# Moving the rounding of hidden rows to GpSimd, the key copies to VectorE, and the turning of the rounded rows behind the third lot of probabilities

## The chip, the core and the metric

The kernel runs as one program on one core of a Trainium2 chip. The metric is the time of one execution on the device in microseconds (us), lower is better. A core has five engines with a queue of instructions each: TensorE (PE in the profile; its weight loads are PEld), VectorE (DVE), ScalarE (ACT), GpSimd (POOL) and SyncE (SP, which only issues transfers here). An engine runs its queue in order; engines meet only at semaphores, so a waiting instruction holds back all that stands behind it on its engine.

## What is computed

The reference is one transformer layer over 8 batches of 128 tokens of width 256, cut here to its parts:

```python
x = x + mixer(adapted(x))          # state-space mixer, LayerNorm inside, output projection
# for every batch of 16 sequences x 4 tokens, together 8 x 128 rows:
q, k, v = rms_rope(x @ Wq.T), rms_rope(x @ Wk.T), x @ Wv.T
o = softmax(mask(q @ keys(cache, k).T) / 16) @ values(cache, v) @ Wo.T
# feed-forward part, called bitlinear twice
def bitlinear(x, w):
    scale = 127 / max(|x|)         # one per row
    return (round(x * scale) / scale) @ (round(clip(w * rms)) / rms).T
x = x + bitlinear(gelu(bitlinear(o, w1)), w2)
```

The feed-forward part has 1024 hidden columns. A row of hidden values (one token, 1024 of them) is scaled by 127 over its largest magnitude and rounded, before it is multiplied by the second weight.

## The kernel before

The first 370 us hold the mixer and the projections to queries, keys and values. All of the change lies in the last 95 us, a software pipeline over the eight batches n = 0 to 7 (`B` is 8), in which each engine has its own list of steps, written out by hand as a loop over n. Nothing plans this order but the source. A loop of it works at several batches at once: the probabilities of batch n, the attention output and the first feed-forward product of n-1, the rounding and turning of the hidden rows of n-2, the second product and the result of n-3, and the scores of n+1 and keys of n+2.

The steps that matter here, with the lines of the profile:

- TensorE: `scores` (L1665) multiplies queries by keys of n+1. `ffn_output` (L1766) is the second feed-forward product. `attention_out` (L1707) is the output projection. `probabilities` (L1699) turns the 16 blocks of exponentials of a batch in four lots of four, q = 0 to 3, between two PSUM banks, so lot 2 waits until ScalarE has copied lot 0 out, and lot 3 until lot 1 is out. `rounded` (L1732) turns the eight blocks of rounded hidden rows of n-2 into PSUM bank 0. `ffn_input` (L1683) turns the rounded attention rows. `keys` (L1651) turns keys and queries of n+2, also into bank 0, and for n+2 of 4 and more waits until the turned hidden rows of n-2 have left that bank (semaphore `s_gte`). `hidden` (L1718) is the first feed-forward product of n-1. `weighted` (L1750) multiplies probabilities by values and by ones.
- VectorE: `weights_out` (L1325 to L1333) divides the attention sums; `quantised` (L1298 to L1308) finds a row's largest magnitude, its scale and its way back, and rounds; `hidden_quantised` calls it for 1024 hidden columns of n-2, `attention_quantised` for 256 attention columns of n-1; `turned_out` (L1355) moves the turned hidden rows of n-2 out of bank 0 and sets `s_gte`; `input_out` (L1362) does that for the attention rows; `finished` (L1370) writes the result of n-3; `masked` (L1283) adds the mask to the scores of n+1, one instruction for each of 8 heads, with the maximum, and L1294 makes the negated maxima `nb`.
- ScalarE: `probabilities_out` (L835) copies each lot of probabilities; a table is loaded and a one-element call made (L849); `keys_out` (L827) copies the keys and queries of n+2 from bank 0; the Gelu of n-1 (L862) reads what `hidden` wrote; the table of exponentials is loaded and eight exponentials of n+1 (L818) run.
- GpSimd issues the last indirect transfers (L612), which end at about 401 us, and then has nothing in its queue.

Of the kernel before, what the change touches and what calls it, by code (L numbers as in the profile page):

```python
# [21 lines left out]
ALU = mybir.AluOpType  # L22
ACT = mybir.ActivationFunctionType
AX = mybir.AxisListType

P = 128
B, T, DM = 8, 128, 256
# [13 lines left out]
AH, AG, HD = 8, 4, 32  # L41
# [10 lines left out]
LN_EPS, RMS_EPS, Q_EPS = 1e-5, 1e-6, 1e-5  # L52
# [4 lines left out]
WORD_MAGIC = MAGIC + 0x6600  # L57
# [38 lines left out]
def build(nc, d, out):  # L96
    ctx = ExitStack()
    with ctx:
# [6 lines left out]
        def sems(names):  # L105
            return [sem("s_" + name) for name in names.split()]
# [79 lines left out]
        s_dve = sem("s_dve")  # L186
# [22 lines left out]
        s_kt, s_kte, s_sc, s_max, s_nb, s_exp = sems("kt kte sc max nb exp")  # L209

        s_pt, s_pte, s_pv, s_o = sems("pt pte pv o")

        s_ao, s_xq, s_xt, s_xte = sems("ao xq xt xte")

        s_h, s_gelu, s_gq, s_gt, s_gte, s_f, s_fin = sems("h gelu gq gt gte f fin")
        s_out = [sem("s_out0"), sem("s_out1")]

        bank = ctx.enter_context(nc.psum_tensor("bank", [P, 8, 512], F32))
# [52 lines left out]
        kq = sb("kq", [P, 2, 512])  # L271
# [31 lines left out]
        amax = sb("amax", [P, 2, B])  # L303
        qscale = sb("qscale", [P, 2, B])
        back = sb("back", [P, 2, B])
        xq = [y_flat[:, 12288 + k * DM:12288 + (k + 1) * DM] for k in range(4)]
# [8 lines left out]
        irms = sb("irms", [P, 2])  # L315
# [3 lines left out]
        gq = (fbuf[:, 0:1024], y_flat[:, 10240:11264])  # L319
# [4 lines left out]
        hid = y_flat[:, 8192:10240].rearrange("p (s n) -> p s n", s=2)  # L324
# [104 lines left out]
        def _(pool):  # L429
# [191 lines left out]
            for n in range(B):  # L621
# [4 lines left out]
                if n in (2, 3):  # L626
                    query_products(QL + n)

        @block.scalar
        def _(act):  # L630

            for u in range(4):
                m, half = u % 2, u // 2
# [136 lines left out]
            for n in range(B):  # L770
# [17 lines left out]
                if n in (4, 5):  # L788
# [4 lines left out]
                                         scale=wrms[:, n - 4:n - 3]).then_inc(s_wq, 1)  # L793
# [27 lines left out]
            def keys_out(n):  # L821

                act.wait_ge(s_kt, n + 1)
                if n >= 2:
                    act.wait_ge(s_sc, 4 * n - 4)
                w = 2 * P if n < 2 else 4 * P
                nc.scalar.copy(kq[:, n % 2, 0:w], bank[:, 0, 0:w]).then_inc(s_kte, 1)  # L827
# [17 lines left out]
            for n in range(B + 1):  # L845
                if n < B:
                    probabilities_out(n, 0, 4)
                    if n:
                        nc.scalar.activation(std[:, 0:1], ones[:, 0:1], ACT.Gelu)  # L849
                else:  # L850
                    act.wait_ge(s_xt, B)
                    act.wait_ge(s_h, B - 2)
                    nc.scalar.activation(xqT[:, (B - 1) % 2, :, :].rearrange("p k n -> p (k n)"), bank[:, 7, 0:P].bitcast(F16),
                                         ACT.Identity, bias=magic[:, 2:3]).then_inc(s_xte, 1)
                if n + 2 < B:
                    keys_out(n + 2)
                if n:
                    m = n - 1
                    if m >= 2:
                        act.wait_ge(s_gq, m - 1)  # L860
                    act.wait_ge(s_h, m + 1)
                    nc.scalar.activation(hid[:, m % 2, :], bank[:, 5:7, :].rearrange("p a n -> p (a n)"),  # L862
                                         ACT.Gelu, scale=back[:, 0, m:m + 1]).then_inc(s_gelu, 1)
                if n + 1 < B:
                    exps(n + 1)
# [5 lines left out]
        def _(dve):  # L871
            step = Count()
# [380 lines left out]
            m = (B - 1) % 2  # L1253
# [18 lines left out]
            query_roots(QL + 3)  # L1272
            nc.vector.tensor_copy(ident16[:], ident).then_inc(s_qall, 1)

            def masked(n):

                s = n % 2
                if n >= 2:
                    dve.wait_ge(s_pt, 4 * n - 4)
                    dve.wait_ge(s_nb, n)  # L1280
                for h in range(AH):
                    dve.wait_ge(s_sc, 4 * n + h // 2 + 1)
                    nc.vector.tensor_tensor_reduce(  # L1283
                        out=nwt[:, s, h * NKEY:(h + 1) * NKEY], in0=bank[:, 1 + h // 2, (h % 2) * NKEY:(h % 2 + 1) * NKEY],
                        in1=maskb[:, n, :], scale=1.0, scalar=NEG, op0=ALU.add, op1=ALU.max,
                        accum_out=mx[:, s, h:h + 1]).then_inc(s_max, 1)
                    if n == 0 and h == AH // 2 - 1:
                        dve.wait_ge(s_max, AH // 2)
                        nc.vector.tensor_scalar(nb[:, 0, 0:AH // 2], mx[:, 0, 0:AH // 2], -SM_SCALE, None, ALU.mult).then_inc(s_nb, 1)
                dve.wait_ge(s_max, 8 * n + 8)  # L1290
                if n >= 2:
                    dve.wait_ge(s_exp, 8 * n - 8)
                h0 = 0 if n else AH // 2
                nc.vector.tensor_scalar(nb[:, s, h0:AH], mx[:, s, h0:AH], -SM_SCALE, None, ALU.mult).then_inc(s_nb, 1)  # L1294
# [17 lines left out]
            for n in range(B):  # L1312
                nc.vector.tensor_scalar(maskb[:, n, :], jm, thr[:, n:n + 1], NEG, ALU.is_lt, ALU.mult).then_inc(s_mask, 1)
            dve.wait_ge(s_mask, B)
            masked(0)
            rotate_queries(QL)
            query_scaled(QL + 2)
            query_scaled(QL + 3)
# [24 lines left out]
            def hidden_quantised(m):  # L1343

                dve.wait_ge(s_gelu, m + 1)
                if m >= 2:
                    dve.wait_ge(s_gt, m - 1)
                quantised(hid[:, m % 2, :], gq[m % 2], 1, m, s_gq)

            def turned_out(m):  # L1350

                dve.wait_ge(s_gt, m + 1)
                if m >= 2:
                    dve.wait_ge(s_f, m - 1)
                nc.vector.tensor_scalar(gqT[:, m % 2, :], turned_bank(m).bitcast(F16), HALF_MAGIC, None, ALU.subtract).then_inc(s_gte, 1)  # L1355
# [16 lines left out]

            for n in range(B):
                if n >= 2:
                    hidden_quantised(n - 2)
                if n:
                    attention_quantised(n - 1)
                if n >= 2:
                    turned_out(n - 2)
                if n:  # L1380
                    input_out(n - 1)
                if n >= 3:
                    finished(n - 3)
                if n + 1 < B:
                    masked(n + 1)
                if n == 0:
                    rotate_queries(QL + 1)
                if n == 1:
                    rotate_queries(QL + 2)
                    rotate_queries(QL + 3)  # L1390
                weights_out(n)
# [9 lines left out]
        def _(pe):  # L1401
# [284 lines left out]
            def probabilities(n, q0, q1):  # L1686

                for q in range(q0, q1):
                    pe.wait_ge(s_exp, 8 * n + 2 * q + 2)
                    if n == 0 and q < 2:  # L1690
                        pe.wait_ge(s_x1, B)
                        pe.wait_ge(s_x1l, B)
                        pe.wait_ge(s_qqn, q + 2)
                    else:
                        pe.wait_ge(s_pte, 4 * n + q - 1)
                        if q == 0 and n >= 2:
                            pe.wait_ge(s_gelu, n - 1)
                    for c in range(4 * q, 4 * q + 4):
                        last = nc.tensor.transpose(bank[:, 5 + q % 2, (c % 4) * P:(c % 4 + 1) * P],  # L1699
                                                   nwt[:, n % 2, c * P:(c + 1) * P], ident)  # L1700
                    last.then_inc(s_pt, 1)
# [20 lines left out]
            def rounded(m):  # L1722

                pe.wait_ge(s_gq, m + 1)
                if m < B - 1:
                    pe.wait_ge(s_kte, min(m + 4, B))
                    if m:
                        pe.wait_ge(s_gte, m)
                else:
                    pe.wait_ge(s_max, 8 * B)  # L1730
                for c in range(FFT):
                    last = nc.tensor.transpose(turned_bank(m)[:, c * 64:(c + 1) * 64].bitcast(F16),  # L1732
                                               low_half(gq[m % 2], c), ident16[:])
                last.then_inc(s_gt, 1)
# [36 lines left out]
            for n in range(B):  # L1771
                if n + 1 < B:
                    scores(n + 1)
                if n >= 3:
                    ffn_output(n - 3)
                if n:
                    attention_out(n - 1)
                probabilities(n, 0, 2)
                if n >= 2:
                    rounded(n - 2)  # L1780
                probabilities(n, 2, 3)
                if n:
                    ffn_input(n - 1)
                probabilities(n, 3, 4)
                if n + 2 < B:
                    keys(n + 2)
                if n == B - 1:
                    weighted(n)
                if n:
                    hidden(n - 1)  # L1790
                if n < B - 1:
                    weighted(n)
# [76 lines left out]
```

## Time and profile before

| | us |
|---|---|
| median of three runs | 476.71 (475.68 to 477.58) |
| profiled execution, its own time | 477.43 |
| span of its trace | 475.6 |
| a loop of the last stage, n = 3 to 5 | 10.04 |
| busy in the span: TensorE, VectorE, ScalarE, GpSimd | 448.4, 344.6, 240.1, 133.0 |

The span goes from the first to the last instruction; the profiled execution's own time is 1.8 us longer than its span. Rows of the timeline give start, duration, engine, line, operation and tiles; `x4` marks four merged instructions, of which the duration is the whole. Instructions overlap a little where one starts while the one before it still writes.

### The profile page before, as it was taken

What the parts mean: (1) busy time and instruction counts of PE and PEld (TensorE: products, weight loads), DVE (VectorE), ACT (ScalarE), POOL (GpSimd) and SP (SyncE); (2) the same over time, 40 slices, a digit from 0 to 9 for tenths busy, and PEclk for the clock granted to TensorE, in tenths of its full rate; (3) what the DMA queues carried; (4) which work ended last, traced back from release to release, by engine and by line L of the source; (5) the groups of instructions that cost most, each with busy time, mean ns of one, the idle gap of its engine ahead of it and who ended that gap; (6) DMA issues with size and microseconds to landing.
All of it is one profiled execution on the core that took longest, in us unless ns stands there. A gap on an engine that the chain in (4) does not pass through costs nothing.

```text
span 475.6 us, 9606 instructions
## 1 busy us (share of the span) xinstructions
PE 448.4 (94%) x3498; PEld 365.6 (77%) x3498; DVE 344.6 (72%) x719; ACT 240.1 (50%) x448; POOL 133.0 (28%) x146
## 2 busy tenths in 40 slices
PE   6999999999999999999999999999999898888874
PEld 2579889889889889789789798888898465565552
DVE  1598794986976867958949947855555667899866
ACT  1353454454544634635544625333154368999972
POOL 1775522503403303303304000335421485000000
PEclk9999999999999999999999999999999879999999
DMA  6667324313523522433431100801100101000000
GB/s 224 252 142 220 103 87 88 111 72 82 132 74 75 116 88 60 127 96 70 132 85 61 31 1 1 327 30 56 45 11 24 46 28 54 1 12 25 13 12 33
DMA packets 27050, 38.63 MB, mean 81 GB/s; under 512 B 3013, under 2 KB 22985, under 8 KB 26640
## 3 DMA queue, kind: packets, MB, share of 16 engines
q1 hardware_dynamic: 25616, 35.98, 26.0%
q0 software_dynamic: 1408, 2.33, 1.8%
q8 instruction: 14, 0.23, 0.2%
q14 instruction: 12, 0.10, 0.1%
HBM read 36.96 MB, written 2.23 MB: 82 GB/s over the span
## 4 chain that ended last, share of the span: by engine, by line
PE 82%; ACT 9%; DVE 3%; issue 3%; DMA 1%; SPq 1%; POOL 0%; DVEq 0%; ACTq 0%
PE bank L1545 12%; PE bank L1464 7%; PE bank L1444 7%; PE bank L1512 7%; PE bank L1446 6%; PE bank L1447 6%; PE bank L1479 5%; PE bank L1493 3%; PE bank L1491 3%; PE bank L1492 3%; PE bank L1480 3%; PE bank L1481 3%; PE bank L1503 3%; ACT nwt L818 3%; PE bank L1699 2%
## 5 line engine op out<-in xcount | busy, mean ns | idle before, releaser
L968 DVE TENSOR_TENSOR_SCAN dec<-dec,con 128x1024 f32<-128x1024 f32 x32 | 76.0, 2379 | 0.9 <-DMA dec<-dec_scratch 0.9
L649 ACT COPY bcT<-bank 128x512 f32<-128x512 f32 x64 | 37.5, 586 | 48.8 <-PE bank L1447 48.7
L1545 PE MATMUL bank<-woutT,y_T 128*128 128x257 f32 x256 | 58.0, 380 | 0.0
L686 ACT ACTIVATE sz<-bank 128x512 f32<-128x512 f32 x32 | 19.1, 598 | 73.9 <-PE bank L1481 70.5
L994 DVE TENSOR_TENSOR gT<-bank,dec 128x512 f32<-128x512 f32 x64 | 40.8, 679 | 20.9 <-PE bank L1464 20.6
L1545 PEld LDWEIGHTS bank<-woutT,y_T 128*128 128x128 f32 x256 | 47.9, 190 | 6.4
L1444 PE MATMUL bank<-h0hi,wbc_hi 128*128 128x512 f32 x128 | 52.4, 410 | 0.0
L1446 PE MATMUL bank<-h0lo,wbc_hi 128*128 128x512 f32 x128 | 50.0, 391 | 0.0
L1447 PE MATMUL bank<-h0hi,wbc_lo 128*128 128x512 f32 x128 | 50.0, 390 | 0.0
L1006 DVE TENSOR_TENSOR ysum<-bank,xd 128x512 f32<-128x512 f32 x32 | 22.1, 689 | 32.9 <-PE bank L1512 22.8
L550 POOL TENSOR_SCALAR woutT<-woutT,gam 128x256 f32<-128x256 f32 x16 | 14.8, 924 | 103.7 <-PE bank L1512 103.7
L1479 PE MATMUL bank<-h0hi,wxz_hi 128*128 128x256 f32 x128 | 39.5, 308 | 0.0
L1464 PE MATMUL bank<-bcT 64*128 64x128 f32 x512 | 37.2, 285 | 0.0
L1492 PE MATMUL bank<-wxz_lo,h0hi 128*128 128x256 f32 x128 | 36.2, 283 | 0.0
L1491 PE MATMUL bank<-wxz_hi,h0hi 128*128 128x256 f32 x128 | 36.2, 283 | 0.0
L1493 PE MATMUL bank<-wxz_hi,h0lo 128*128 128x256 f32 x128 | 36.2, 283 | 0.0
L1464 PEld LDWEIGHTS bank<-bcT 64*128 64x128 f32 x512 | 31.1, 187 | 6.6 <-issue 5.6
L1481 PE MATMUL bank<-h0hi,wxz_lo 128*128 128x256 f32 x128 | 36.1, 282 | 0.0
L1480 PE MATMUL bank<-h0lo,wxz_hi 128*128 128x256 f32 x128 | 36.1, 282 | 0.0
L1512 PE MATMUL bank<-gT,x_sb 128*64 128x128 f32 x512 | 35.0, 279 | 0.1
L1512 PEld LDWEIGHTS bank<-gT,x_sb 128*64 128x64 f32 x512 | 27.3, 136 | 5.5 <-issue 5.2
L1444 PEld LDWEIGHTS bank<-h0hi,wbc_hi 128*128 128x128 f32 x128 | 24.0, 187 | 9.5 <-ACT bcT L649 2.7
(254 smaller groups left out, 1004.5 us busy)
## 6 DMA issues: line engine op xcount, KB each, us to landing
dec<-dec_scratch SPq DMA_DIRECT2D x32, 512.0 KB, 5.3
wbc<-in_wbc SPq DMA_DIRECT2D x8, 512.0 KB, 6.3
wxz<-in_wxz SPq DMA_DIRECT2D x8, 512.0 KB, 3.5
woutT<-in_woutT SPq DMA_DIRECT2D x1, 2080.0 KB, 11.8
nwt<-in_w SPq DMA_DIRECT2D x2, 1024.0 KB, 8.8
x<-in_x SPq DMA_DIRECT2D x2, 512.0 KB, 4.8
newkv_scratch<-kvrow SPq DMA_DIRECT2D x8, 128.0 KB, 1.7
out_x<-y_T SPq DMA_DIRECT2D x8, 128.0 KB, 1.7
```

Of the source, the lines that this page charges most:

```text
L968: nc.vector.tensor_tensor_scan(of, of, eye, 0.0, ALU.mult, ALU.add).then_inc(s_scan, 1)
L1444: nc.tensor.matmul(bank[:, u % 2, :], wbc_hi[:, k, ms], h0hi[:, k, sl], start=k == 0, stop=False)
L1446: nc.tensor.matmul(bank[:, u % 2, :], wbc_hi[:, k, ms], h0lo[:, k, sl], start=False, stop=False)
L1447: last = nc.tensor.matmul(bank[:, u % 2, :], wbc_lo[:, k, ms], h0hi[:, k, sl], start=False, stop=k == KD - 1)
L1464: last = nc.tensor.matmul(bank[:, 2 + 2 * s + e, b * PT + i * T:b * PT + (i + 1) * T], bcT[rows, i, ts], bcT[rows, 2 + i, ts], start=True, ...
L1479: nc.tensor.matmul(to, wxz_hi[:, k, zs], h0hi[:, k, pair], start=k == 0, stop=False)
L1480: nc.tensor.matmul(to, wxz_hi[:, k, zs], h0lo[:, k, pair], start=False, stop=False)
L1491: nc.tensor.matmul(to, h0hi[:, k, ts], wxz_hi[:, k, 0:GW], start=k == 0, stop=False)
L1492: nc.tensor.matmul(to, h0hi[:, k, ts], wxz_lo[:, k, 0:GW], start=False, stop=False)
L1493: last = nc.tensor.matmul(to, h0lo[:, k, ts], wxz_hi[:, k, 0:GW], start=False, stop=k == KD - 1)
L1512: last = nc.tensor.matmul(bank[e * HP:(e + 1) * HP, 6, i * PT + b * T:i * PT + (b + 1) * T], x_sb[:, s, b * GW + h * HP:b * GW + (h + 1) * ...
L1545: last = nc.tensor.matmul(bank[:, 4 + n % 2, 0:DM + 1], y_T[:, c, n * T:(n + 1) * T], woutT[:, c, 0:DM + 1], start=c == 0, stop=c == FT - 1)
```

## The change

- `keys_out(n + 2)` leaves ScalarE's loop (the copies of keys 0 and 1 ahead of the loop stay). VectorE gets `keys_moved(n + 2)` as its last step but one, behind the second half of `masked`.
- `hidden_quantised` of the first six batches is split. VectorE keeps the maximum, the scale and the way back (`hidden_scale`); GpSimd does the scaling and rounding of 128x1024, when `s_scale` says that the scale is there.
- VectorE's order in a loop becomes: scale of hidden rows, attention rows rounded, `input_out`, `finished`, four heads of `masked`, `turned_out`, four heads of `masked`, `keys_moved`, `weights_out`.
- TensorE's order: `rounded(n - 2)` goes from behind lot 1 of the probabilities to behind lot 3, just ahead of `keys(n + 2)`.

The last two batches' hidden rows are rounded on VectorE as before.

```diff
@@ gpsimd, at its end
+            for m in range(B - 2):
+                pool.wait_ge(s_scale, m + 1)
+                pool.wait_ge(s_gelu, m + 1)
+                if m >= 2:
+                    pool.wait_ge(s_gt, m - 1)
+                nc.gpsimd.tensor_scalar(gq[m % 2], hid[:, m % 2, :], qscale[:, 1, m:m + 1], WORD_MAGIC, ALU.mult, ALU.add).then_inc(s_gq, 1)
@@ scalar
-                if n + 2 < B:
-                    keys_out(n + 2)
@@ vector
+            def keys_moved(n):
+
+                dve.wait_ge(s_kt, n + 1)
+                dve.wait_ge(s_sc, 4 * n - 4)
+                nc.vector.tensor_copy(kq[:, n % 2, :], bank[:, 0, :]).then_inc(s_kte, 1)
...
+            def hidden_scale(m):
+
+                dve.wait_ge(s_gelu, m + 1)
+                nc.vector.tensor_reduce(amax[:, 1, m:m + 1], hid[:, m % 2, :], AX.X, ALU.max, apply_absolute_value=True).then_inc(s_dve, 1)
+                dve.wait_ge(s_dve, step.next())
+                nc.vector.tensor_scalar(amax[:, 1, m:m + 1], amax[:, 1, m:m + 1], Q_EPS, 1.0 / 127.0, ALU.max,
+                                        ALU.mult).then_inc(s_dve, 1)
+                dve.wait_ge(s_dve, step.next())
+                nc.vector.reciprocal(qscale[:, 1, m:m + 1], amax[:, 1, m:m + 1]).then_inc(s_scale, 1)
+                nc.vector.tensor_tensor(back[:, 1, m:m + 1], amax[:, 1, m:m + 1], irms[:, 1:2], ALU.mult).then_inc(s_dve, 1)
+                step.next()
...
             for n in range(B):
                 if n >= 2:
-                    hidden_quantised(n - 2)
+                    hidden_scale(n - 2)
                 if n:
                     attention_quantised(n - 1)
-                if n >= 2:
-                    turned_out(n - 2)
-                if n:
                     input_out(n - 1)
                 if n >= 3:
                     finished(n - 3)
                 if n + 1 < B:
-                    masked(n + 1)
+                    masked(n + 1, 0, AH // 2)
+                if n >= 2:
+                    turned_out(n - 2)
+                if n + 1 < B:
+                    masked(n + 1, AH // 2, AH)
+                if n + 2 < B:
+                    keys_moved(n + 2)
@@ tensor
-                probabilities(n, 0, 2)
-                if n >= 2:
-                    rounded(n - 2)
-                probabilities(n, 2, 3)
+                probabilities(n, 0, 3)
                 if n:
                     ffn_input(n - 1)
                 probabilities(n, 3, 4)
+                if n >= 2:
+                    rounded(n - 2)
                 if n + 2 < B:
                     keys(n + 2)
```

## Rows read from the trace of the kernel before

**Rows 1.** Windows view: us; then busy us of each engine; granted clock, DMA

```profile
427.95:438.00 10.05, 8.82 (x97) 6.21 (x96) 9.18 (x35) 9.66 (x19) 0.00 (x0) 1.00 0.05 15
```

**Rows 2.** Timeline of ScalarE in loops n = 4 and 5

```profile
429.94 0.57 ACT L827 COPY kq<-bank 128x512 f32<-128x512 f32 x1
430.41 1.12 ACT L862 ACTIVATE y_T<-bank,back 128x1024 f32<-128x1024 f32 x1
...
436.05 1.04 ACT L835 COPY y_T<-bank 128x512 f32<-128x512 f32 x2
```

**Rows 3.** Timeline of TensorE in the same stretch

```profile
428.67 1.02 PE L1718 MATMUL bank<-w1q,y_T 128*128 128x512 bf16 x4 [0.32 <-ACT y_T L835]
...
434.22 1.03 PE L1707 MATMUL bank<-woT,y_T 128*128 128x256 f32 x4
435.08 1.04 PE L1699 MATMUL bank<-con,nwt 128*128 128x128 f32 x8
435.96 0.61 PE L1732 MATMUL bank<-ident,y_T 128*128 128x128 f16 x8
436.76 0.63 PE L1699 MATMUL bank<-con,nwt 128*128 128x128 f32 x4 [0.19 <-ACT y_T L835]
437.22 0.27 PE L1683 MATMUL bank<-ident,y_T 128*128 128x128 f16 x2
437.33 0.61 PE L1699 MATMUL bank<-con,nwt 128*128 128x128 f32 x4
437.78 0.27 PE L1651 MATMUL bank<-con,kv_old 128*128 128x128 f32 x1
...
438.71 1.02 PE L1718 MATMUL bank<-w1q,y_T 128*128 128x512 bf16 x4 [0.33 <-ACT y_T L835]
```

**Rows 4.** Timeline of VectorE in the same stretch

```profile
431.62 0.45 DVE L1325 STREAM_TRANSPOSE y_T<-bank 128x256 f32<-128x256 f32 x1 [0.49 <-PE bank L1750]
...
434.60 0.16 DVE L1303 RECIPROCAL qscale<-amax 128x1 f32<-128x1 f32 x1
...
434.85 0.75 DVE L1308 TENSOR_SCALAR y_T<-y_T,qscale 128x1024 f32<-128x1024 f32 x1
435.52 0.42 DVE L1298 TENSOR_REDUCE amax<-bank 128x1 f32<-128x256 f32 x1
...
436.41 0.48 DVE L1308 TENSOR_SCALAR y_T<-bank,qscale 128x256 f32<-128x256 f32 x1
436.81 0.68 DVE L1355 TENSOR_SCALAR y_T<-bank 128x1024 bf16<-128x1024 f16 x1
437.54 0.29 DVE L1362 TENSOR_SCALAR y_T<-bank 128x256 bf16<-128x256 f16 x1
...
438.14 0.41 DVE L1283 CUSTOM_DVE_ANT_0 nwt<-bank,y_T 128x256 f32<-128x256 f32 x1
...
439.51 0.42 DVE L1283 CUSTOM_DVE_ANT_0 nwt<-bank,y_T 128x256 f32<-128x256 f32 x1
```

**Rows 5.** GpSimd's groups by form: line, names, shapes, count, busy, mean ns, idle

```profile
L550 POOL TENSOR_SCALAR woutT<-woutT,gam 128x256 f32<-128x256 f32 x16 | 14.8, 924 | 103.7 <-PE bank L1512 103.7
```

**Rows 6.** Timelines of GpSimd and VectorE where they meet, in two places

```profile
79.75 1.97 POOL L531 TENSOR_SCALAR y_T<-y_T 128x576 f32<-128x576 f32 x1
80.13 2.74 DVE L968 TENSOR_TENSOR_SCAN dec<-dec,con 128x1024 f32<-128x1024 f32 x1
...
301.57 2.40 POOL L565 TENSOR_TENSOR x<-x,rows 128x1024 f32<-128x1024 f32 x1 [39.45 <-DMA x<-in_x]
```

**Rows 7.** Two lines of the program: duration ns min/median/max, first and last start

```profile
L968 DVE TENSOR_TENSOR_SCAN dec<-dec,con x32: 2265/2280/2830, 33.0 to 284.1; 128x1024 f32<-128x1024 f32 x32
...
L1111 DVE TENSOR_SCALAR rbuf<-rbuf x2: 227/1304/2381, 301.5 to 301.7; 128x128 f32<-128x128 f32 x2
```

**Rows 8.** Timelines of VectorE and TensorE at the pipeline's start and end

```profile
400.54 0.89 DVE L1203 TENSOR_TENSOR q_all<-rbuf 128x128 f32<-128x128 f32 x4
...
458.44 0.64 PE L1750 MATMUL bank<-y_T,kv_old 128*32 128x256 f32 x8 [0.68 <-ACT y_T L835]
```

More of the change, by code:

```diff
@@ L211, in build @@
         s_pt, s_pte, s_pv, s_o = sems("pt pte pv o")
-        s_ao, s_xq, s_xt, s_xte = sems("ao xq xt xte")
+        s_ao, s_xq, s_xt, s_xte, s_scale = sems("ao xq xt xte scale")
         s_h, s_gelu, s_gq, s_gt, s_gte, s_f, s_fin = sems("h gelu gq gt gte f fin")
@@ L1273, in _, with masked @@
             nc.vector.tensor_copy(ident16[:], ident).then_inc(s_qall, 1)
-            def masked(n):
+            def keys_moved(n):
+                dve.wait_ge(s_kt, n + 1)
+                dve.wait_ge(s_sc, 4 * n - 4)
+                nc.vector.tensor_copy(kq[:, n % 2, :], bank[:, 0, :]).then_inc(s_kte, 1)
+            def masked(n, h0, h1):
                 s = n % 2
-                if n >= 2:
+                if n >= 2 and h0 == 0:
                     dve.wait_ge(s_pt, 4 * n - 4)
                     dve.wait_ge(s_nb, n)
-                for h in range(AH):
+                for h in range(h0, h1):
                     dve.wait_ge(s_sc, 4 * n + h // 2 + 1)
@@ L1289, in masked @@
                         nc.vector.tensor_scalar(nb[:, 0, 0:AH // 2], mx[:, 0, 0:AH // 2], -SM_SCALE, None, ALU.mult).then_inc(s_nb, 1)
+                if h1 < AH:
+                    return
                 dve.wait_ge(s_max, 8 * n + 8)
@@ L1314, in _ @@
             dve.wait_ge(s_mask, B)
-            masked(0)
+            masked(0, 0, AH)
             rotate_queries(QL)
@@ L1777, in _ @@
                     attention_out(n - 1)
-                probabilities(n, 0, 2)
-                if n >= 2:
-                    rounded(n - 2)
-                probabilities(n, 2, 3)
+                probabilities(n, 0, 3)
                 if n:
```

## The prediction

> **What bounds the kernel now.** I read the timelines of the last stage engine by engine, after the windows view, and then the chain of waits. The loops n = 2 to 5 take 10.04 us each (`hidden` starts at 428.67 and 438.71, [rows 3]). In such a loop ScalarE is busy for 9.66 of 10.05 us, VectorE for 9.18, TensorE for 8.82, GpSimd not at all, and TensorE's granted clock is 1.00, the 2.4 GHz level [rows 1]. The chain of waits runs along ScalarE: copies of probabilities, table load, key copy, Gelu, table load, exponentials; TensorE appears in it only where a copy waits for lots 2 and 3. The key copy holds the Gelu back by 0.47 us (430.41 less 429.94) [rows 2]. The first product `hidden` ends at 429.69 [rows 3], 0.72 before the Gelu that reads it starts, so it has that much slack and no more. VectorE has the least slack after ScalarE.
>
> So the change takes 0.47 us from the engine that sets the period and 0.67 us (434.85 to 435.52, the start of what follows) from the second one, and pays with a longer way on TensorE and VectorE. The question is whether that way still fits in a loop.
>
> **The order that the change makes.** In loops n = 2 to 5 `hidden(n-1)` stands on TensorE behind `keys(n+2)`, which waits for `turned_out(n-2)` (same PSUM bank). Before, `turned_out` ran at 436.81, early, and `keys` at 437.78 found it done [rows 3, 4]. Now `turned_out` stands on VectorE behind `input_out`, `finished` and four heads of `masked`, and `rounded` behind lot 3. So the Gelu waits for `hidden`, that for `keys`, that for `turned_out`, and that for the four heads. Behind `hidden` comes `weighted`, whose end starts `weights_out`, and with it the next loop. This closes a ring over TensorE and VectorE which I add up from the end of one `hidden` (call it H) to the end of the next, with today's distances:
>
> - H to the start of `weights_out`: 431.62 - 429.69 = 1.93 [rows 3, 4]
> - to the start of `attention_out` (with `ffn_output` ahead of it): 434.22 - 431.62 = 2.60
> - to the first transpose of lot 0: 0.86; four transposes 0.63 [rows 3]; to the copy 0.02
> - the copy's start to that of lot 2: 436.76 - 436.05 = 0.71 [rows 2, 3]
> - lot 2 and `ffn_input` to the start of `input_out`: 437.54 - 436.76 = 0.78
> - `input_out`, `finished`, four heads: 439.51 - 437.54 = 1.97 [rows 4]
> - `turned_out` 0.68, handing over 0.05, four transposes of `keys` 0.45 (437.33 to 437.78 is four), `hidden` 1.02.
>
> Sum: 1.93 + 2.60 + 0.86 + 0.63 + 0.02 + 0.71 + 0.78 + 1.97 + 0.68 + 0.05 + 0.45 + 1.02 = 11.70 us. ScalarE's own ring is 10.04 - 0.47 = 9.57, so it is no longer the bound: it waits some 2 us (11.81, the period reached below, less 9.57) for `hidden` in each such loop. Its exponentials are not late for lot 0: the Gelu starts 0.02 behind H, the first copy comes 5.64 behind the Gelu (436.05 - 430.41), at H + 5.66, and lot 0 is turned at H + 6.02.
>
> **GpSimd's instruction.** Its 128x1024 form of scale and add, from SBUF to SBUF, is not in the trace. Nearest rows: 0.924 us for 256 columns with a column scalar [rows 5], 1.97 for 576 [rows 6]; their slope is 3.27 ns a column, so 1024 columns come to 1.97 + 448 x 0.00327 = 3.44 us (3.45 below), which I take. Below, the two-input form of 1024 columns took 2.40 [rows 6]; above, a second operation may cost as much as half of the first: 5.0. The scale is there 434.60 + 0.16 - 431.62 = 3.14 behind the start of `weights_out` [rows 4], so GpSimd starts at H + 1.93 + 3.21 = H + 5.14 and ends at H + 8.59. `rounded` then takes 0.61 [rows 3] with 0.05 for the handing over: it ends at H + 9.25, and VectorE reaches `turned_out` at H + 9.50. Hidden, by 0.25 us: beyond 3.7 us the instruction sets the period.
>
> **GpSimd and VectorE at the same memory.** The scan, 2.28 us as a rule (the median of 32, [rows 7]), took 2.74 beside GpSimd's tensor-scalar and so began 82.87 - 2.28 = 80.59, which is 0.84 behind the start of GpSimd's 1.97 us [rows 6]. Beside a two-input instruction of 2.40 us that began at 301.57 [rows 6], a VectorE instruction of 128 columns, alone 0.23, began at 301.7, took 2.38 [rows 7] and ended with it. So VectorE can be held, for 0.84 of 1.97 by the kind of instruction that is added here. Scaled to 1024 columns that is 1.49 us, to H + 6.63. The one that meets it is `back` of the attention rows, which reads two SBUF columns: it is due 0.72 behind the reduction, which starts when `attention_out` ends (H + 5.59), so at H + 6.31. It goes 0.32 late, rounding (0.48, [rows 4]) ends at H + 7.28 and not at 6.96. TensorE would have issued `ffn_input` at H + 7.22 behind lot 2; it now waits to 7.33. Cost in the ring: 0.11. Bounds: 0, to 2.1 if the hold lasts the whole instruction (a rival, below). If the one-column scale of the attention rows is held too, 0.3 more. Period: 11.70 + 0.11 = 11.81.
>
> The Trainium skill, "SBUF — State Buffer", section "Who interferes with whom", says that of a GpSimd instruction and a VectorE instruction with two SBUF inputs the first one keeps the shared ports for its whole duration and the other fully blocks. The two-input case above agrees with that; the tensor-scalar case let the scan in after 0.84 of 1.97 us. By the page the time is that of the first rival.
>
> **The small items.** `keys_moved` is 512 PSUM columns: 0.41 for 256 with a mask and 0.68 for 1024 of half size [rows 4]; I take 0.62. In the loops it ends about H + 0.6, far ahead of `weights_out` at H + 1.93. In loop 0 it also pushes the rotation of queries behind it, and with it GpSimd's last transfers, by some 2 us; the keys for batch 4 are wanted only 10 us later. In loop 1 it stands ahead of rotations of 0.89 us that end at 401.43 [rows 8], so `weights_out(1)` starts at 402.03.
>
> **The sum, in absolute times.** Loop 2 has no `finished` and no `ffn_output`; there GpSimd is last: 402.03 + 3.21 + 3.45 = 408.69, `rounded` 0.66, `turned_out` 0.73, `keys` 0.50, `hidden` 1.02: H = 411.60. (VectorE would be free for `turned_out` at about the same time, 409.3.) Before it was some 409.6. Loops 3, 4, 5: 3 x 11.81 = 35.43, H = 447.03. Loop 6 has no `keys`: GpSimd ends at H + 8.59, eight transposes of `rounded` follow (0.05, and 0.49 until the next can be issued), and `hidden` ends 1.02 later, at H + 10.15, 457.18. Loop 7 has `weighted` behind `rounded(5)`: 457.18 + 9.13 = 466.31. Before, that instruction started at 458.44 [rows 8], and from there to the end both kernels have the same work in the same order. The shift is +7.9 us.
>
> Profiled execution: 477.43 + 7.9 = 485.3. Its time lies 0.7 over the median of the runs, by which it would be 484.6. I forecast 485.0, slower by 1.7%.
>
> **Rivals.**
>
> 1. *VectorE is held for the whole of GpSimd's instruction.* `back` ends at H + 8.59 + 0.14 = 8.73, the attention rows are rounded by 9.24, `ffn_input` follows, and lot 3 and `input_out` behind it: the latter at H + 9.57. The ring is 9.57 + 1.97 + 0.68 + 0.05 + 0.45 + 1.02 = 13.74. Loop 2 ends 1.9 later than above, the three loops are 5.8 longer, loop 6 (Gelu behind a late lot 3) 1.6, loop 7 1.5: 485.0 + 10.8 = 496. For it: the two-input case. Against it: the tensor-scalar case, the same kind of instruction.
> 2. *GpSimd's instruction is long.* Beyond 3.7 us the period is its length plus 8.1. At 5.0 us it is 13.1: 3 x 1.3 and three times about 1.5 (loops 2, 6, 7) make 8.4 more, 493. For it: two operations and no such row; against it: the slope of two rows.
> 3. *ScalarE stays the bound and the change gains.* Place: the wait of `keys` for `turned_out`. If that were over early enough for `hidden` to end when ScalarE is ready (its old time less 0.47), five key copies of 0.47 would go: 477.43 - 2.35 = 475.1, faster than before. It decides at a `turned_out` that ends 1.52 (0.05 + 0.45 + 1.02) before that, H + 8.1 in a period of 9.57; the row for the heads puts it at H + 10.2. To fall short by 2 us several distances would have to shrink, and only the rounding that left VectorE helps, and that ends behind lot 2 anyhow.
> 4. *Nothing to measure:* ring and gain cancel (period near 10.04), 477.
>
> **Chances.** Forecast family (481 to 490) 0.66; rival 1 0.14; rival 2 0.09; rival 3 0.06; rival 4 0.05. Slower by over 0.5% (2.4 us, about what a measurement can tell from none): 0.66 + 0.14 + 0.09 = 0.89. Range: the forecast's own bounds are 484 (GpSimd 2.4 us) to 488 (one-column scale held as well); down to 481.5 it allows for handings over that I took too long, up to 494 it takes in rival 2 and a hold between both cases.
>
> **What would show it.** After: a period near 11.8 in loops 3 to 5; ScalarE's Gelu waiting about 2 us for `hidden`; `keys` on TensorE right behind `turned_out`; GpSimd's instruction of 3.4 us over before `turned_out` is due; `back` of the attention rows longer than 0.14 by about 0.3. A `back` of 2.5 us and a late `ffn_input` would be rival 1; a Gelu with no idle time ahead of it, rival 3.

## The result and the profile after

The changed kernel takes 489.47 us (median of 4 runs, 488.02 to 490.84), the kernel before 477.14 (4 runs): ratio 1.0254, 95% interval 1.0235 to 1.0274. It is slower, by 12.3 us; the forecast was 485.0 with a range of 481.5 to 494.0. The profiled execution took 488.02 with a span of 486.2, 10.6 over the span before.

Two loops of the pipeline, TensorE first; they answer [rows 3].

```profile
422.35 1.03 PE L1746 MATMUL bank<-w1q,y_T 128*128 128x512 bf16 x4
...
427.91 1.03 PE L1735 MATMUL bank<-woT,y_T 128*128 128x256 f32 x4
428.77 1.04 PE L1727 MATMUL bank<-con,nwt 128*128 128x128 f32 x8
430.14 0.63 PE L1727 MATMUL bank<-con,nwt 128*128 128x128 f32 x4 [0.33 <-ACT y_T L842]
...
431.16 0.61 PE L1760 MATMUL bank<-ident,y_T 128*128 128x128 f16 x8
433.83 0.30 PE L1679 MATMUL bank<-con,kv_old 128*128 128x128 f32 x1 [2.06 <-DVE y_T L1380]
...
434.30 1.05 PE L1746 MATMUL bank<-w1q,y_T 128*128 128x512 bf16 x4
...
436.98 1.83 PE L1778 MATMUL bank<-y_T,ones 128*32 128x256 f32 x16
```

The first and the last `hidden` (L1746) are 11.95 apart, where they were 10.04. The bracket is the new wait: `keys` (L1679) stands idle for 2.06 us until `turned_out` (L1380) is done. The last row is `weighted` behind the second of these stretches: 1.83 us for 16 instructions that take 1.05 elsewhere.

ScalarE, VectorE and GpSimd in the same loop; they answer [rows 2, 4]. ScalarE:

```profile
435.44 1.11 ACT L867 ACTIVATE y_T<-bank,back 128x1024 f32<-128x1024 f32 x1 [1.98 <-PE bank L1746]
```

VectorE:

```profile
429.70 0.14 DVE L1318 TENSOR_TENSOR back<-amax,irms 128x1 f32<-128x1 f32 x1
...
430.92 0.29 DVE L1387 TENSOR_SCALAR y_T<-bank 128x256 bf16<-128x256 f16 x1 [0.56 <-PE bank L1711]
...
432.89 0.69 DVE L1380 TENSOR_SCALAR y_T<-bank 128x1024 bf16<-128x1024 f16 x1
...
435.06 0.69 DVE L1284 COPY kq<-bank 128x512 f32<-128x512 f32 x1
```

GpSimd:

```profile
428.54 1.13 POOL L634 TENSOR_SCALAR y_T<-y_T,qscale 128x1024 f32<-128x1024 f32 x1 [10.87 <-DVE qscale L1371]
```

The Gelu waits 1.98 us for `hidden`. `input_out` at 430.92 and `turned_out` at 432.89 are 1.97 apart, as summed. GpSimd takes 1.13 us and not 3.45, and is over at 429.67, just before the attention rows' `back` comes at 429.70.

The windows view, cut at the starts of `hidden` in loops n = 2 to 6 and of `weighted` in loop 7 (457.62 to 467.29 and on). Columns as in [rows 1]:

```profile
410.36:422.35 11.99, 8.83 (x97) 6.23 (x94) 9.12 (x35) 9.40 (x16) 1.12 (x1) 1.00 0.04 12
422.35:434.30 11.95, 8.84 (x97) 6.24 (x95) 9.11 (x35) 9.40 (x16) 1.13 (x1) 1.00 0.03 11
434.30:447.88 13.58, 10.46 (x96) 6.69 (x94) 9.10 (x35) 9.39 (x16) 1.13 (x1) 0.87 0.04 12
447.88:457.62 9.74, 8.37 (x93) 5.78 (x90) 6.90 (x24) 8.04 (x15) 1.12 (x1) 1.00 0.01 2
457.62:467.29 9.67, 7.29 (x75) 5.03 (x75) 8.13 (x32) 9.20 (x17) 1.13 (x1) 1.00 0.04 14
467.29:476.87 9.58, 7.12 (x62) 3.75 (x62) 6.10 (x17) 4.14 (x6) 0.00 (x0) 0.96 0.05 15
476.87:486.20 9.33, 4.63 (x24) 3.01 (x24) 3.85 (x8) 1.11 (x1) 0.00 (x0) 0.50 0.13 42
```

Three loops of one and the same work take 11.99, 11.95 and 13.58. In the third the granted clock is 0.87 on average (in the 2 us from 436 it is 0.50, the 1.2 GHz level). The last 9.33 us run at 0.50 altogether. Before, the loop was at 1.00 [rows 1], the last 7.6 us at 0.95, and from `weighted` of loop 7 to the end of the span it was 475.6 - 458.44 = 17.16 us [rows 8]; now it is 486.2 - 467.29 = 18.91.

So the 10.6 us of the two spans split like this. Loop 2's `hidden` starts at 410.36, some 1.8 later than before. Loops 3 to 5 add 37.52 - 3 x 10.04 = 7.4, of which 13.58 - 11.95 = 1.6 is clock. Loops 6 and 7 give 0.3 back (9.74 and 9.67 against 10.04 and 9.69). The tail adds 1.75. Without the two clock terms (3.4) it is 7.2 us; the forecast had 7.9.

### The profile page after: what moved, and what is told of

The parts are those of the page before. It is cut to its first block, busy times and chain, and to the rows that moved or that the text cites. A ratio compares the mean times of both kernels' runs of the same rounds, so it can differ in the third digit from the quotient of the medians.

```text
span 486.2 us, 9608 instructions
## 1 busy us (share of the span) xinstructions
PE 451.8 (93%) x3498; PEld 366.9 (75%) x3498; DVE 345.1 (71%) x719; ACT 238.3 (49%) x442; POOL 140.2 (29%) x152
## 4 chain that ended last, share of the span: by engine, by line
PE 86%; DVE 7%; issue 3%; DMA 2%; ACT 2%; POOL 0%; SPq 0%; DVEq 0%; POOLq 0%; ACTq 0%
PE bank L1573 11%; PE bank L1492 7%; PE bank L1472 7%; PE bank L1540 7%; PE bank L1474 6%; PE bank L1475 6%; PE bank L1507 4%; PE bank L1521 3%; PE bank L1520 3%; PE bank L1519 3%; PE bank L1508 3%; PE bank L1509 3%; PE bank L1778 3%; PE bank L1531 3%; PE bank L1727 2%
## 5 line engine op out<-in xcount | busy, mean ns | idle before, releaser
L693 ACT ACTIVATE sz<-bank 128x512 f32<-128x512 f32 x32 | 19.1, 598 | 73.9 <-PE bank L1509 70.5
```

## The experiments

Each ran on the same chip as a kernel before of its own, so ratios are to that.

**The moves without the new order.** The edit of the changed kernel, on VectorE and the same on TensorE:

```diff
@@ vector
-                    input_out(n - 1)
-                if n >= 3:
-                    finished(n - 3)
-                if n + 1 < B:
-                    masked(n + 1, 0, AH // 2)
                 if n >= 2:
                     turned_out(n - 2)
+                if n:
+                    input_out(n - 1)
+                if n >= 3:
+                    finished(n - 3)
                 if n + 1 < B:
-                    masked(n + 1, AH // 2, AH)
+                    masked(n + 1, 0, AH)
@@ tensor
-                probabilities(n, 0, 3)
+                probabilities(n, 0, 2)
+                if n >= 2:
+                    rounded(n - 2)
+                probabilities(n, 2, 3)
```

> The changed kernel with the order of before on TensorE and VectorE (rounded between lots 1 and 2, turned_out right behind the attention rows, eight heads of masked in one piece); GpSimd still rounds and VectorE still copies keys. Theory (the whole loss is the order: hidden waits for keys, keys for turned_out, that for four heads): the ring falls apart, ScalarE's ring of 9.57 us or VectorE's of about 9.7 (5.60 from weights_out to input_out, 3.55 to the end of nb, 0.6 for the key copy) sets the period, five loops gain about 0.3 each, time 475 to 476, a shade faster than before. Rival (the moves themselves cost, by GpSimd holding VectorE or by the key copy ahead of weights_out): the period stays over 10.04 and the time over 478.

Measured: 476.73, ratio 0.9994 (0.9975 to 1.0012). The period is 9.8 and the 2 us of waiting are gone: the whole loss was in the order. Timelines of TensorE (two loops) and VectorE:

```profile
418.32 0.81 PE L1745 MATMUL bank<-w1q,y_T 128*128 128x512 bf16 x3 [0.39 <-ACT y_T L842]
...
421.24 1.15 PE L1692 MATMUL bank<-kq 32*128 32x256 f32 x16 [0.25 <-DVE kq L1284]
...
428.12 0.81 PE L1745 MATMUL bank<-w1q,y_T 128*128 128x512 bf16 x3 [0.37 <-ACT y_T L842]
```

```profile
420.42 0.17 DVE L1307 TENSOR_SCALAR nb<-mx 128x8 f32<-128x8 f32 x1
420.50 0.69 DVE L1284 COPY kq<-bank 128x512 f32<-128x512 f32 x1
421.11 0.44 DVE L1338 STREAM_TRANSPOSE y_T<-bank 128x256 f32<-128x256 f32 x1
```

ScalarE was relieved of 0.47 a loop and only 0.24 came out: VectorE now runs from `input_out` through the heads and the key copy to `weights_out` without a gap, and the scores wait for the copy. Over five loops that is 1.2 us, as in its span (474.3 against 475.6), but in the medians it cannot be told from nothing.

**The new order without the moves.** The changed kernel with `hidden_quantised` and `keys_out` of before put back:

```diff
@@ gpsimd: the loop over m taken out
@@ scalar
+                if n + 2 < B:
+                    keys_out(n + 2)
@@ vector
-                    hidden_scale(n - 2)
+                    hidden_quantised(n - 2)
...
-                if n + 2 < B:
-                    keys_moved(n + 2)
```

> Only the order of the change: rounded behind lot 3, turned_out between the halves of masked; keys are copied by ScalarE and hidden rows rounded by VectorE as before. Theory (order is the whole loss): period 11.9 to 12.0, the same idle 2 us of ScalarE ahead of the Gelu, minus the copy that now fits into it; time 488 to 491 like the change. Rival (the moves carry a good part of it): under 484.

Measured: 488.5, ratio 1.0228 (1.0189 to 1.0268). The order alone makes the change's loss, to within the intervals. TensorE has the same wait of 2.06 us ahead of `keys`, and the period is 12.00:

```profile
422.13 0.30 PE L1673 MATMUL bank<-con,kv_old 128*128 128x128 f32 x1 [2.06 <-DVE y_T L1376]
...
434.13 0.40 PE L1673 MATMUL bank<-con,kv_old 128*128 128x128 f32 x1 [2.06 <-DVE y_T L1376]
```

**`turned_out` ahead of the heads.**

```diff
+                if n >= 2:
+                    turned_out(n - 2)
                 if n + 1 < B:
-                    masked(n + 1, 0, AH // 2)
-                if n >= 2:
-                    turned_out(n - 2)
-                if n + 1 < B:
-                    masked(n + 1, AH // 2, AH)
+                    masked(n + 1, 0, AH)
```

> The changed kernel with turned_out ahead of all eight heads instead of between them; rounded still behind lot 3. Theory (ring as forecast): four heads, 1.38 us, leave the ring, but then turned_out waits for rounded, so the period falls by about 1.0, to 10.9, in loops 3 to 5 and a bit less in loop 2: some 4 us less than the change, 485. And with a shorter idle stretch TensorE's clock may not fall in the loops, another 1.6 less. Rival (the heads are not in the ring): no change, 489.

Measured: 481.94, ratio 1.0103 (1.0069 to 1.0137), better than the 485 expected. Starts of `hidden` in loops 3 and 4, from the timeline of TensorE:

```profile
420.36 0.81 PE L1744 MATMUL bank<-w1q,y_T 128*128 128x512 bf16 x3
...
431.22 0.81 PE L1744 MATMUL bank<-w1q,y_T 128*128 128x512 bf16 x3
```

The period is 10.86, as forecast to 0.04; so the heads are in the ring. In the profiled executions the span fell by 6.0 us (486.2 to 480.2). Of these 4.4 are the ring (1.1 in loop 2, 3.3 in loops 3 to 5), and 1.6 are the clock: 1.6 saved in loop 5 and 1.75 in the tail, 1.8 lost in loop 7, where the granted clock is 0.50 from 458 to 460. The medians lie 7.5 apart; where the rest comes from no trace shows.

**`hidden` ahead of `keys`.**

```diff
@@ tensor
-                if n + 2 < B:
-                    keys(n + 2)
                 if n == B - 1:
                     weighted(n)
                 if n:
                     hidden(n - 1)
+                if n + 2 < B:
+                    keys(n + 2)
```

> The changed kernel with one swap on TensorE: hidden(n-1) ahead of keys(n+2), so that it does not wait for turned_out; weighted still stands behind both. Theory (ring through keys): the Gelu no longer waits (idle time ahead of it under 0.3 us), hidden's 1.0 us leaves the ring, the period falls from 11.95 to 11.0, TensorE's idle stretch ahead of keys from 2.06 to about 1.1 and the clock stays up: 483 to 486. Rival (ScalarE's late Gelu was what set the period): it falls to 9.7 to 10.0 and the time to 478.

Measured: 481.19, ratio 1.0071 (1.0054 to 1.0088), below the 483 to 486 expected. TensorE:

```profile
419.24 1.02 PE L1746 MATMUL bank<-w1q,y_T 128*128 128x512 bf16 x4 [0.32 <-ACT y_T L842]
420.98 0.30 PE L1679 MATMUL bank<-con,kv_old 128*128 128x128 f32 x1 [0.71 <-DVE y_T L1380]
...
430.32 1.02 PE L1746 MATMUL bank<-w1q,y_T 128*128 128x512 bf16 x4 [0.32 <-ACT y_T L842]
```

The period is 11.08, near the 11.0 expected; the rest of the gain is clock, as no loop is slowed and the tail takes 479.3 - 462.14 = 17.2. The Gelu has no idle time ahead of it any more, and still the loop is 1.0 longer than before: ScalarE now waits later, for lot 0. So the late Gelu was not the price; the price is the ring through `keys`, `weighted` and `weights_out`. The rival fell.

**Each move by itself, in the order of before.** The two are the first experiment with `hidden_quantised` put back, or with `keys_out` put back.

> Before, with the key copies of batches 2 to 7 on VectorE behind masked and nothing else changed; rounding on VectorE. Theory (the rounding fits into 0.47 us of idle time that VectorE has without it, so moving it to GpSimd buys nothing): period 9.8 to 9.9 as with both moves in the old order, 476 to 477. Rival (VectorE needs the relief to take the copy): period 10.2 to 10.5, 478 to 479.5.

> Before, with the rounding of batches 0 to 5 on GpSimd and nothing else changed; keys are copied by ScalarE. Theory (ScalarE's ring of 10.04 stays the bound, and GpSimd's 1.13 us is over before rounded wants it): period 10.04, 477. Rival (VectorE's relief brings the attention rows earlier and that is worth something): 9.8, 476 or less.

Measured: keys only 477.11, ratio 0.9991 (0.9977 to 1.0005), period 9.93 (`hidden` at 418.60 and 428.53); rounding on GpSimd only 477.56, ratio 0.9993 (0.9984 to 1.0003), period 10.04. The key copy alone shortens the loop by 0.11, and GpSimd's help brings 0.13 more on top of it and nothing alone. No version beats the kernel before by what can be measured.

**The clock.** Matmuls whose results are not used, in TensorE's idle stretch:

```diff
@@ tensor
                 if n >= 2:
                     rounded(n - 2)
+                if 2 <= n < B - 2:
+                    pe.wait_ge(s_pte, 4 * n + 4)
+                    for _ in range(10):
+                        nc.tensor.matmul(bank[:, 5, 0:P], ident, con[:, 0:P], start=True, stop=True)
                 if n + 2 < B:
                     keys(n + 2)
```

> The changed kernel with ten 128-column matmuls on TensorE in the 2 us in which it idles between rounded and keys (loops 2 to 5), into a bank that is free; their results are not used. Theory (1.6 of the period of 13.6 in one loop and 1.8 of the tail are TensorE's clock at 1.2 GHz after idle stretches): the granted clock in the loops stays 1.00, all periods are 11.9 to 12.0, the span falls by 1.6 (loops) and maybe 1.8 more (tail), and times spread less: 486 to 488. Rival (the long loop had another cause, or the matmuls delay keys): no gain, 489.5 or more.

Measured: 486.31, ratio 1.0189 (1.0170 to 1.0208). The ten took 2.5 us and made each of these loops 0.5 longer, and the kernel still ran 3 us faster. A second version had `range(4)`:

> The changed kernel with four 128-column fp32 matmuls in TensorE's idle stretch ahead of keys, not ten: ten took 2.5 us and put keys 0.5 late, four should take 1.0 and be over before turned_out is. Theory (the ring is 11.95 and the clock is a cost of its own): all loops 3 to 5 take 11.95, granted clock 1.00 in them, tail of 17.2 to 17.6 us instead of 18.9, 484 to 485.5, that is 1.2 to 2 under the version with ten. Rival (only a full stretch keeps the clock up): one loop of 13 us or more remains and the time is 486 to 489.

Measured: 484.54, ratio 1.0152 (1.0134 to 1.0171). Windows view, in round stretches; the last reaches to the end:

```profile
421.50:433.50 12.00, 9.94 (x101) 7.19 (x102) 9.16 (x35) 9.46 (x17) 1.13 (x1) 1.00 0.04 12
433.50:445.50 12.00, 9.94 (x101) 7.19 (x102) 9.16 (x35) 9.46 (x17) 1.13 (x1) 1.00 0.04 13
...
464.00:482.90 18.90, 10.97 (x103) 6.80 (x104) 10.90 (x27) 6.63 (x9) 0.00 (x0) 1.00 0.09 29
```

and its TensorE timeline:

```profile
434.66 0.81 PE L1746 MATMUL bank<-w1q,y_T 128*128 128x512 bf16 x3
...
446.61 0.81 PE L1746 MATMUL bank<-w1q,y_T 128*128 128x512 bf16 x3
...
465.79 0.64 PE L1778 MATMUL bank<-y_T,kv_old 128*32 128x256 f32 x8 [0.23 <-ACT y_T L842]
```

The clock is 1.00 throughout, the loop in which the changed kernel took 13.58 takes 11.95, and from `weighted` of loop 7 to the end it is 482.9 - 465.79 = 17.1, the 17.16 of before. More work on TensorE makes the kernel 4.9 us faster (489.47 to 484.54, beside 477.14 and 477.26 for the kernel before). That is the clock, in loops and tail together, and what is left over is the ring: ratio 1.0152, 7.3 us in the spans.

How much of this belongs to the new order the other profiled executions show. Four kernels leave TensorE idle for 2.06 us in each of three loops: the changed one, the order alone, and the two further down that change GpSimd's queue. In each of them the clock fell right behind such a stretch, once in the changed kernel and twice in the others, and each fall made a loop 1.3 to 1.7 us longer. With matmuls in the stretch, with the 0.7 us that `hidden` ahead of `keys` leaves, and in the order of before, no loop was slowed; with the 0.98 us of `turned_out` ahead of the heads one was, loop 7. The slow tail does not follow the stretch. The order alone has a tail of 486.5 - 469.37 = 17.1. Rounding on GpSimd alone, with loops of 10.04, has one of 476.0 - 456.92 = 19.1, with its last products at 1.89 us where they take 1.03 in the loops:

```profile
456.92 0.64 PE L1777 MATMUL bank<-y_T,kv_old 128*32 128x256 f32 x8 [0.68 <-ACT y_T L842]
...
467.82 1.89 PE L1793 MATMUL bank<-sqs,y_T 128*128 128x256 bf16 x8 [1.21 <-ACT y_T L846]
...
471.34 1.89 PE L1793 MATMUL bank<-sqs,y_T 128*128 128x256 bf16 x8 [0.79 <-DVE y_T L1382]
```

So the slow loops go with the idle stretch. That the slow tail comes from the change is not shown, and up to 1.75 of the 4.9 us may be chance.

**Where GpSimd holds VectorE.** An instruction of 128x256 ahead of each rounding shifts it into the way of `back`:

```diff
@@ gpsimd
+                nc.gpsimd.tensor_scalar(wsr[:], wsr[:], 1.0, None, ALU.mult).then_inc(s_extra, 1)
+                pool.wait_ge(s_extra, m + 1)
```

> The changed kernel with a 128x256 one-operation tensor-scalar of GpSimd (0.92 us in the trace of before) ahead of each of its roundings, so that the rounding (1.13 us in loops 2 to 7) runs from 4.26 to 5.39 us behind the start of weights_out, and is under way when VectorE's way back (two SBUF columns, 0.14 us alone) comes at 4.39. Theory A (VectorE is held until GpSimd's instruction ends, as in loop 2 of the changed kernel): that instruction takes about 1.1 us in each loop, ffn_input comes 0.6 later, period 12.5 without clock changes. Theory B (held for 0.43 of the instruction, as the forecast took it from the scan): about 0.45, period 12.0. Theory C (not held): 0.14.

Measured, in one execution: 492.29. GpSimd and VectorE:

```profile
417.74 1.12 POOL L637 TENSOR_SCALAR y_T<-y_T,qscale 128x1024 f32<-128x1024 f32 x1
```

```profile
418.01 0.85 DVE L1321 TENSOR_TENSOR back<-amax,irms 128x1 f32<-128x1 f32 x1
```

The one-column instruction (0.14 alone) ends at 418.86, which is GpSimd's end, 417.74 + 1.12. In the next three loops it takes 0.90 and again ends with GpSimd's. From `keys` of loop 2 (410.16) to `keys` of loop 3 (422.68) it is 12.52, the period of theory A; the next two, 14.03 and 13.85, were slowed by the clock. Theory A holds for GpSimd's two-operation form, with 0.85 to 0.90 in place of 1.1. The Trainium skill, "SBUF — State Buffer", section "Who interferes with whom", says it so (first come keeps the shared ports for the whole instruction), and this run agrees.

**GpSimd's forms.** Eight more instructions behind its last rounding:

> The changed kernel with eight tensor-scalar instructions of GpSimd more, behind its last rounding, on tiles that nothing uses any more: 1024 columns with two operations and a column scalar, with one operation and a column scalar, with one operation and a constant, with two and constants, the last two once more in place, and 256 columns with one and with two operations in place of 1024. Theory A (two operations are the fast form): the two-operation forms take 1.1, the one-operation forms 3.3 to 3.5, at 256 columns 0.85 to 0.92 against 0.35. Theory B (writing in place is what is slow): the in-place forms take 3.4, all others 1.1. Theory C (the number of columns decides): all 1.1 and 0.9.

Measured, in one execution, two rows of the timeline, and the two lines with their smallest, median and largest duration (L648 has one operation, L650 two):

```profile
466.37 1.13 POOL L650 TENSOR_SCALAR q_all<-q_all,qscale 128x1024 f32<-128x1024 f32 x1
467.59 2.85 POOL L648 TENSOR_SCALAR q_all<-q_all,qscale 128x1024 f32<-128x1024 f32 x1
```

```profile
L648 POOL TENSOR_SCALAR q_all<-q_all x3: 847/2768/2772, 470.5 to 478.5; 128x1024 f32<-128x1024 f32 x2, 128x256 f32<-128x256 f32 x1
L650 POOL TENSOR_SCALAR q_all<-q_all x3: 404/1044/1044, 473.4 to 479.4; 128x1024 f32<-128x1024 f32 x2, 128x256 f32<-128x256 f32 x1
```

With constants, in place or not, 1024 columns take 1.04 with two operations and 2.77 with one; 256 columns take 0.40 and 0.85. Two operations are the fast form, as theory A had it, though one operation is at 2.8 and not at 3.3. In place changes nothing. The one operation was a multiplication each time.

## Why the forecast was right in direction and short in size

The sign and the mechanism held: the ring through `hidden`, `weighted`, `weights_out`, the lots, `input_out`, four heads, `turned_out` and `keys` is what takes the time, shown by the two halves of the change run apart, by the heads taken out and by the swap of `hidden` and `keys`. Step by step:

- *The period.* 11.81 forecast, 11.95 to 11.99 measured. Of the twelve terms of the sum eleven came out to 0.02. The one I mis-sized is the handing over from `turned_out` to `keys`: 0.05 in the sum, 0.25 in the profile (432.89 + 0.69 = 433.58, then 433.83). It is 0.25 too where `keys` stood idle for only 0.98 or 0.71 us, in the two versions that move `turned_out` or `hidden`, so the length of the wait does not make it; what does is not shown. The sum without the hold was 11.70, 0.25 short; the 0.11 for a hold that did not occur hid nearly half of that, which is luck.
- *GpSimd's instruction.* 3.45 forecast from rows that have one operation, 1.13 measured; the experiment on forms shows why. It was hidden either way in loops 3 to 5. In loop 2 I had it last too, and it ended at 406.38, long before `turned_out` at 408.95; `hidden` ended at 411.39 (411.60 forecast) by VectorE's way, which I had put at about the same time. In loops 6 and 7, where I let it gate, it did not: 9.74 and 8.65 (from the end of `hidden` at 458.64 to 467.29) against 10.15 and 9.13. Over the whole stage the forecast shift of 7.9 is 7.2 without the clock, by errors that offset each other: 0.2 too much in loop 2, 0.5 too little in loops 3 to 5, 0.9 too much in loops 6 and 7.
- *The hold.* I took a hold of 0.43 of the instruction, hence 0.11 in the ring. Wrong in size for this form, as GpSimd holds to its end, and wrong in effect, since the shorter instruction ends 0.03 us before `back` comes. In loop 2 they do meet: `back` took 0.53 there. Rival 1 had the right rule and the wrong length. The scan that I scaled from [rows 6] does not follow that rule: held to GpSimd's end at 81.72 it would have ended at 84.0, and it ended at 82.87. GpSimd's instruction there has one operation; whether that is the reason no run tests.
- *The tail and the clock.* The step that failed was "from there to the end both kernels have the same work in the same order", with nothing added. The work is the same, the clock is not. I had read a granted clock of 1.00 [rows 1] and counted 2 us of new idle time a loop for ScalarE, but did not ask what the same stretch does to TensorE, which stands idle in it just as long. In the profiled execution the clock cost 1.6 in a loop, which goes with the stretch, and 1.75 in the tail, of which that is not shown; against the version with four matmuls it is 4.9 in the medians. That version's 484.54 lies 0.5 from the forecast, so the clock is about the whole distance between 485.0 and 489.5.
- *The small items.* `weights_out` of loop 1 started at 402.02 (402.03 forecast); the key copy took 0.69 and did not show in loops 3 to 5.
- *Rivals.* ScalarE is not the bound (it waits 1.98 us), and nothing cancels. The time lies nearer to rival 2's 493 than to the forecast, but not by its mechanism.

Left open: what brings the clock down in the tail, and where it falls in an execution that was not profiled. Runs of the changed kernel took 488.0 or 490.8, with spans of 486.2 and 489.0; which loop was slow in the longer ones no trace shows. The version with the order alone had a mean clock of 0.88 and 0.85 in two loops of its profiled run, and 1.00 from there almost to the end.

## What to carry to other kernels

In a software pipeline over several engines, the engine that is busiest sets the period only as long as no ring of waits is longer: before moving a step behind others, add up the ring from one turn to the next, in each queue that it passes, and take the longest of these sums. Here ScalarE's ring was shortened by 0.47 us while a ring of 11.95 was tied in behind it. And where a new wait leaves TensorE idle for about 2 us in each turn, price its clock too: all four kernels with that stretch lost 1.3 to 1.7 us in one loop or two, and the version with half of the stretch filled by matmuls that nobody needed had no slow loop and ran 4.9 us faster.

## What the runs showed of the hardware

- TensorE's granted clock fell to the 1.2 GHz level right behind idle stretches of 2.06 us, in one or two of the three such loops of each of four kernels, not in the first loop in three of them, and stayed at the 2.4 GHz level when 1.16 or 2.50 us of matmuls stood in that stretch. In the last 9 us of an execution it fell or stayed up whether or not the loops ahead had such stretches: 18.9 and 17.1 us of tail with them, 19.1 and 17.1 without.
- GpSimd's tensor-scalar of 128x1024 fp32 takes 1.04 to 1.13 us with two operations and 2.77 to 2.85 with one. The Trainium skill, "GPSIMD Engine Reference", section "4.1 Engine selection", calls one-input work on it roughly line-rate. Beside VectorE's 0.75 us for the same rounding [rows 4], the form with two operations (1.13) comes near to that, and the one with a single operation (2.77) does not.
- A one-column VectorE instruction with two SBUF operands waited for the end of GpSimd's two-operation instruction, taking 0.85 to 0.91 us for 0.14 us of work, and did not wait where it came 0.03 us behind that end.
